# One projection product of 64 positions in place of two of 32

**Trace summary.** The page is one execution under the profiler, slowest core; times in us unless marked ns, Lnnn a source line. Parts: engine busy times, 40 slices in busy tenths (PEclk is TensorE's granted clock), DMA queues, the critical chain, the costliest instruction groups (busy, mean ns, idle before and its releaser), DMA issues.

```text
span 1878.9 us, 118939 instructions; the slowest of 8 cores (1843.4 to 1878.9 us)
## 1 busy us (share of the span) xinstructions
PE 1623.8 (86%) x53926; PEld 1140.9 (61%) x53926; DVE 1500.1 (80%) x2743; ACT 1298.2 (69%) x2280; POOL 678.0 (36%) x601
## 2 busy tenths in 40 slices
PE   4789999898889989889898998899899999887873
PEld 2456666566666666666666666666566666665652
DVE  6548888878888898878878887787878888777775
ACT  3468776777777777677777777677677778666652
POOL 6343343334333333333434333343334334222310
PEclk9879999899999999989999999999999999999885
DMA  5232232323223232222323222232222322211123
GB/s 153 56 105 58 68 90 57 86 59 89 59 68 88 60 88 61 76 70 69 88 58 89 63 84 64 67 81 62 84 55 68 91 69 57 61 44 54 43 57 100
DMA packets 113429, 136.20 MB, mean 72 GB/s; under 512 B 27345, under 2 KB 101521, under 8 KB 110869
## 3 DMA queue, kind: packets, MB, share of 16 engines
q1 hardware_dynamic: 112917, 128.52, 24.6%
HBM read 30.27 MB, written 44.96 MB: 40 GB/s over the span
## 4 chain that ended last, share of the span: by engine, by line
PE 70%; issue 12%; DVE 9%; ACT 2%; DVEq 0%; ACTq 0%
PE Vs L583 28%; PE Cv L489 15%; PE Ob L520 10%; PE Db L560 7%; PE Zp L537 4%; DVE prod L1035 4%; PE Ob L548 3%; PE Cv L462 1%; DVE yp L1044 1%; DVE dw L949 1%; PE Cv L451 1%; DVE rel L1011 1%; DVE dw L956 1%; DVE xa L965 1%; ACT dist L785 1%
## 5 line engine op out<-in xcount | busy, mean ns | idle before, releaser
L583 PE MATMUL Vs<-z,xw 32*56 32x48 f32 x32256 | 667.6, 220 | 105.5 <-issue 92.5
L583 PEld LDWEIGHTS Vs<-z,xw 32*56 32x56 f32 x32256 | 540.9, 132 | 310.0 <-issue 240.3
L1035 DVE TENSOR_TENSOR prod<-Vs,wy 120x432 f32<-120x432 f32 x896 | 507.5, 599 | 261.8 <-PE Vs L583 259.4
L785 ACT ACTIVATE dist<-Db 128x448 f32<-128x448 f32 (+1 forms) x560 | 280.9, 502 | 373.0 <-PE Db L560 368.4
L1044 DVE TENSOR_REDUCE yp<-prod 120x16 f32<-120x864 f32 x448 | 470.9, 1051 | 11.6
L489 PE MATMUL Cv<-asp,dw 128*64 128x448 f16 x2520 | 370.9, 375 | 10.6 <-DVE xa L965 4.5
L793 ACT ACTIVATE xw<-dist 128x448 f32<-128x448 f32 (+1 forms) x560 | 302.4, 540 | 17.8
L1250 POOL TENSOR_TENSOR bsp<-xn,bsp 64x784 f16<-64x784 f32 x128 | 211.9, 1655 | 275.9 <-ACT bsp L731 274.2
L520 PE MATMUL Ob<-bsp,woff 128*32 128x224 f16 x5376 | 233.6, 271 | 43.9 <-issue 43.4
L1239 POOL TENSOR_TENSOR asp<-xn,asp 64x784 f16<-64x784 f32 x128 | 207.7, 1623 | 171.8 <-ACT asp L731 165.7
L1259 POOL TENSOR_TENSOR oh<-omx,oh 64x224 f16<-64x224 f32 x224 | 135.8, 606 | 334.7 <-ACT oh L754 322.1
(11 more groups left out here) (134 smaller groups left out, 1605.1 us busy)
## 6 DMA issues: line engine op xcount, KB each, us to landing
awin<-asp SPq DMA_DIRECT2D x448, 58.0 KB, 2.3
bwin<-bsp SPq DMA_DIRECT2D x448, 58.0 KB, 2.3
xa<-in_x SPq DMA_DIRECT2D x16, 1568.0 KB, 7.6
x<-xn SPq DMA_DIRECT2D x64, 392.0 KB, 3.4
offsets<-om SPq DMA_DIRECT2D x112, 112.0 KB
x_own<-xa SPq DMA_DIRECT2D x128, 24.5 KB
xa<-x_own SPq DMA_DIRECT2D x4, 784.0 KB, 10.3
out<-last_mem SPq DMA_DIRECT2D x8, 392.0 KB, 4.0
```

What stands on the lines that cost most here:

```text
L583: last = mm(dst.rearrange("p (o k r) -> p o k r", o=OWN, k=TAPS)[:, :, k, :], xw[at:at + BC, g % 2, k, PXB * rp:PXB * rp + PXB], z[at:at + ...
L785: f(dist[:, d % 3, :, :].rearrange("p a n -> p (a n)")[:, 0:n], Db[:, 0:n], ACT.Abs).then_inc(s["dist_a"], 1)
L1035: v.tensor_tensor(prod[:, n % 2, i, :, :], Vs[u % 4][0:PXP, 0:m * OWN].rearrange("p (o m) -> p o m", o=OWN), wy[:, g % 2, 2 * rp + i, :, : ...
```

**Starting point.**

| what | value |
|---|---|
| time, median of 3 | 1867.05 us (1866.6 to 1883.13) |
| profiled execution, its own time | 1880.71 us |
| its span (slowest core; cores 1843.4 to 1878.9) | 1878.9 us |
| PE busy, instructions | 1623.8 us (86%), 53926 matmuls |
| DVE, ACT, POOL busy | 1500.1 (80%), 1298.2 (69%), 678.0 us (36%) |
| chain that ended last | PE 70%, issue 12%, DVE 9%, ACT 2% |
| granted TensorE clock, mean of the core profiled | 0.94 |

**Computes.**

```python
x = x + _L0_conv_ref(_gn(x), ...)          # 32 images, 64 channels, 56 x 56
x = x + _L1_conv_ref(_gn(x), ...)
# inside _L1_conv_ref
om = conv3x3(x, w_off) + b_off             # 27 offset and mask channels
dy, dx, m = om[:, :9], om[:, 9:18], sigmoid(om[:, 18:])
sampled = bilinear(x, py(dy), px(dx)) * m  # 9 taps per pixel
y = einsum('nckhw,ock->nohw', sampled, w) + b
y = relu(batch_norm(y))
```

**Change tried.**

`bsp` and `bwin` get 66 columns instead of 58: the two blocks of 32 positions lie side by side (columns 1 to 32 hold positions 0 to 31, columns 33 to 64 hold positions 24 to 55). ScalarE and GpSimd write 64 columns a row instead of 56, with a view of their inputs in which the blocks overlap. `project` takes both blocks as one stationary operand of 64 positions.

```diff
-AW, BW, PADH = W + 2, W + 2, H + 2
+AW, BW, PADH = W + 2, 2 * BC + 2, H + 2
...
+        def two_blocks(rows):
+            return bass.AP(rows.tensor, rows.offset,
+                           [rows.ap[0], [W, CROWS], [XOFF[1] - XOFF[0], 2], [1, BC]])
...
# offset_tap
-                            at, col = 64 * i + 32 * blk, k % 3 + BLK * blk
+                            at, col = 64 * i + 32 * blk, k % 3 + (BLK + BC - XOFF[1]) * blk
...
# project
-                            for blk in range(2):
-                                at, col = 64 * i + 32 * blk, 1 + XOFF[blk]
-                                last = mm(Zp[at:at + 32, KO * r:KO * r + KO], bsp[:, i, 1 + ZG * j + r, col:col + BC],
-                                          w1[:, part, :], start=(part == 0), stop=(part == 1))
+                            last = mm(Zp[64 * i:64 * i + 64, KO * r:KO * r + KO], bsp[:, i, 1 + ZG * j + r, 1:1 + 2 * BC],
+                                      w1[:, part, :], start=(part == 0), stop=(part == 1))
...
# ScalarE
+            def b_blocks(q, c, img):
+                lo = 64 * img
+                f(bsp[lo:lo + 64, img, 1 + c * CROWS:1 + (c + 1) * CROWS, 1:1 + 2 * BC].rearrange("p r (b w) -> p r b w", b=2),
+                  two_blocks(xa[lo:lo + 64, q % 3, c * CPX:(c + 1) * CPX]), ACT.Identity,
+                  scale=sc2[lo:lo + 64, :], bias=bi2[lo:lo + 64, :]).then_inc(s["b_hi"], 1)
...
-                high(bsp, q, c, img, sc2, bi2, s["b_hi"])
+                b_blocks(q, c, img)
...
# GpSimd
-                    gp.tensor_tensor(bsp[64 - lo:128 - lo, img, at, 1:1 + W],
-                                     xn2[lo:lo + 64, :].rearrange("p (r w) -> p r w", w=W),
-                                     bsp[lo:lo + 64, img, at, 1:1 + W], ALU.subtract).then_inc(s["b_lo"], 1)
+                    gp.tensor_tensor(bsp[64 - lo:128 - lo, img, at, 1:1 + 2 * BC].rearrange("p r (b w) -> p r b w", b=2),
+                                     two_blocks(xn2[lo:lo + 64, :]),
+                                     bsp[lo:lo + 64, img, at, 1:1 + 2 * BC].rearrange("p r (b w) -> p r b w", b=2),
+                                     ALU.subtract).then_inc(s["b_lo"], 1)
```

**Effect.** Faster: a run takes 3.8% less time than it did.

The kernel with the change took 1802.59 us (median of 5, 1794.48 to 1819.03) against 1867.05 us. The ratio is 0.9616, with a 95% interval of 0.9555 to 0.9677: 3.8% faster, about 70 us. In some executions one die ran at a lower clock (two of the five after, 1817 and 1819 us); the ratio leaves such executions out.

The account below looks back on a forecast made before the run. The prediction took TensorE to bound the kernel where the change acts (chain 70% PE, 12% issue). Streaming -4, issue gaps -8 and wider writes +5 made about -7 us: 1860 us, range 1838 to 1884 us.

Parts of the forecast that it names:

- the supply term: Issue gaps in TensorE's work: 7% fewer instructions, gaps 12% of the span, half from supply, saving about 8 us.
- Streaming, -4 us: In projection calls, two tiles of 64 need 33 ns a round, saving some 4 us over 128 calls.
- Wider writes of ScalarE and GpSimd, +5 us: 64 columns a row lengthen the writes by 19 and 30 us; ScalarE's costs the path perhaps 5 us.
- The way to slower: In the projection, 64-column loads take 15 ns longer, unhidden: 27 us, giving 1894 us; slower by over 1%: 0.18.
- The way to a clear gain: A projection call bound by instruction count: 28 fewer save 31 us, giving 1836 us; faster by over 1%: 0.25.

**Why the prediction was wrong.**

The forecast was 1860 us, no change within 1%, with a range down to 1838 us. The measured time was 1802.59 us, a ratio of 0.9616.

**Main cause.** The change takes 7168 instructions out of the densest stretch of TensorE's program, where a call of `project` had 56 products and now has 28. TensorE's program arrives in packets of 16,384 bytes, a block of 256 instructions each, in 99% of cases at least 3.3 us apart. Where TensorE used a block up faster, it mostly stood still at the block's edge until the next had landed. Those stops fell from 183 to 79 us a core (163 to 79 in number). All gaps of 0.4 us or more in TensorE's work that no semaphore ends fell from 218 to 141 us, while the mean span of a core fell by 79 us. With the old layout and products of 32 positions, but the product with the low part of the weights left out, so that a call had 28 products, the kernel took 0.9532 of before, with 88 us of such stops. With the same sums left out and each remaining product cut in two, so that a call had 56 products again, it took 1.0023 of before, with 186 us. Of the 101 us between the mean spans of these two, 68 us are gaps that no semaphore ends and 26 us are calls that streamed longer. Neither has the new layout or products of 64 positions, so neither of these is needed for the gain.

**The step that failed: the supply term was mis-sized.** The prediction named it ("the change takes 7% of TensorE's instructions, the gaps are 12% of the span, and if half of them come from supply that is about 8 us") and took the waits to shrink in proportion to the total count. They do not. Before, 164 of 424 blocks of a core were used up in under 3.3 us, and 124 of these ended in a stop; after, only 96 of 396, with 54 stops. Blocks used up in 3.3 to 4 us stopped in 34 of 140 cases before, and slower ones hardly ever (3 of 121). The term was -77 us (all gaps that no semaphore ends; -104 us at the edges of blocks alone) in place of -8. When 93% of the removed pairs of load and product were added back by cutting products of the first convolution in two, in stretches where a cut product still takes about 0.1 us, only about 40% of the gain was lost (some 15 to 65% by the intervals), and a part of that because the cut products took longer by themselves. The place counts, not only the number.

**Streaming, -4 us: right.** The prediction read from spacing and column cost that four tiles of 32 and two tiles of 64 take the same time a round. From first to last start a call's products took 442 ns before and 449 ns after. From the first start to the next product of another group it is 570 and 478 ns where the distance product (bank Db) follows (about three calls in four), and 465 and 577 ns where the offset product (bank Ob) follows, on average 41 ns less; x 128 calls that is 5 us.

**Wider writes of ScalarE and GpSimd, +5 us: the writes grew less than forecast, and their cost on the path is not resolved.** They grew to 1127 and 1852 ns, not to 1180 and 1890. With the new layout and its wider writes, but the old 56 products of 32 positions, the kernel took 0.9993 of before (0.9924 to 1.0062, that is from -14 to +12 us).

**The way to slower, a load of 64 columns that no longer hides behind 72 streamed ones, +27 us: did not happen.** 449 ns over 27 steps are 16.6 ns a product, 33 ns for a round of two; before, 442 ns over 55 steps were 8.0 ns, 32 ns for a round of four. It is nearer the edge than the prediction had it: with each product of the new kernel cut in two of 36 columns, products still started 16.4 ns apart, and the call doubled to 0.90 us.

**The way to a clear gain, a call bound by the number of its instructions, 0.24 us a call: right in its direction, wrong in its mechanism.** The call itself streams no faster. The cost of its instructions is paid at block edges, in sampling and offset products that may stand far from it: in one core of before, 112 us of the gaps that no semaphore ends lay ahead of sampling instructions, 58 us ahead of those of the offset convolution and 16 us ahead of the projection's own.

Part of the gain was given back: gaps that a semaphore ends, where TensorE waits mostly for VectorE or ScalarE, rose from 67 to 99 us. Part came on top: time at half the TensorE clock fell from 206 to 165 us a core. At half speed, work of TensorE that took 41 us would take half of that, so at most some 20 us of the 34 us by which all shorter steps shrank are the clock's (an estimate; no run held the clock apart). That fewer stops bring the clock back was not shown: the kernel with 28 extra one-column products a call had only 12 us of stops, and spent 1145 us a core at half the clock.

**What to carry to other kernels.**

When an engine's idle time is put down to "issue" in the middle of a run of equal instructions, count the engine's instructions between two such stops, waits for semaphores included; if it is 256 or a multiple, and a packet of the instruction queue ended shortly before each restart, the engine was out of program, and the remedy is fewer instructions in the stretches that consume them fastest, here products and loads of 4 to 8 ns each. Size such a term by the number of 256-instruction blocks that are used up faster than the packets of the instruction queue can follow, not by the share of instructions removed. Here a merge of matmuls that saved hardly any array time was worth 3.8%, most of it for this reason.

**What the runs showed of the hardware.**

- TensorE's program came 256 instructions at a time, in packets that took 0.88 us at least and 1.1 us in the median, and TensorE went on about 1.4 us after a packet's end. Why packets begin over 1.1 us after TensorE enters the block ahead (median), in some cases over 2 us, stays open.
- Short products, each with its own load, have a floor of spacing. Four narrow tiles side by side started 8.0 ns apart with 72 columns and 7.5 ns with 36, which is 30 to 32 ns a tile; two wide tiles 16.6 and 16.4 ns, or 33 ns a tile. The Trainium skill, page "TensorE: Matmul & The Clock Gate", section "Wait — 56ns, not 53.3ns?", gives a floor of about 25 ns from start to start however few the columns. These runs show such a floor for each tile, somewhat higher, and not for the engine: across tiles, starts came every 7.5 ns.
- A one-column product of 32 positions between wide products on the same half of the columns broke their overlap: starts 0.14 to 0.20 us apart in place of 0.017, and the kernel took 1.31 of before. Whether it is the change of width or the shared bank that does it was not tried.
